# Cross attention: the first round of scores moved behind the last key tile of the half sequence before, and the last value projection behind tile 11

## What was changed

Round 0 of the scores of half `g + 2` is issued behind the turn of tile 12 of half `g`; before, it came behind the turn of tile 0 of half `g + 1`. The first one is issued ahead of the loop. VectorE's maxima of that round move in the same way, behind the move of tile 12, and each round waits for the turns of the tiles that it overwrites in `maps`. The last value projection of a half comes behind the turn of tile 11: in even halves it was behind tile 12, in odd halves (a projection of 65 keys) behind tile 9.

```diff
--- before.py
+++ after.py
@@ -289,8 +289,9 @@
 
 GROUPS = HALVES * NB
 K_AT = {1: 0, 4: 1, 7: 2, 10: 3}
-V_AT = [{3: 0, 6: 1, 9: 2, 12: 3}, {3: 4, 6: 5, 9: 6}]
-ROUND_AT = {0: 0, 2: 1, 4: 2, 6: 3}
+V_AT = [{3: 0, 6: 1, 9: 2, 11: 3}, {3: 4, 6: 5, 11: 6}]
+ROUND_AT = {2: 1, 4: 2, 6: 3}
+NEXT_ROUND_AT = KT - 1
 SUM_AT = 9
 LATE = 7
 FIRST_UNITS = 15
@@ -312,10 +313,13 @@
 def round_order():
 
     order = [("score", 0, c, j) for c in range(4) for j in range(4)]
+    order += [("score", 1, 0, j) for j in range(4)]
     for g in range(GROUPS):
         for t in range(KT):
             if t in ROUND_AT and g + 1 < GROUPS:
                 order += [("score", g + 1, ROUND_AT[t], j) for j in range(4)]
+            if t == NEXT_ROUND_AT and g + 2 < GROUPS:
+                order += [("score", g + 2, 0, j) for j in range(4)]
             if t == SUM_AT and g:
                 order.append(("sums", g - 1))
     order.append(("sums", GROUPS - 1))
@@ -537,6 +541,7 @@
                 k_unit(0, k)
             pe.wait_ge(set_up, 2)
             pe.wait_ge(project_free, FIRST_UNITS)
+            scores(1, 0)
             for g in range(GROUPS):
                 m, h = g // 2, g % 2
                 for t in range(KT):
@@ -545,6 +550,8 @@
                     turn(g, t)
                     if t in ROUND_AT and g + 1 < GROUPS:
                         scores(g + 1, ROUND_AT[t])
+                    if t == NEXT_ROUND_AT and g + 2 < GROUPS:
+                        scores(g + 2, 0)
                     if t in K_AT and m + 1 < NB:
                         k_unit(m + 1, 4 * h + K_AT[t])
                     if t in V_AT[h] and m + 1 < NB:
@@ -622,8 +629,8 @@
                 if chunk == 0 and j == 0:
                     if masked and g % 2 == 0:
                         dve.wait_ge(mask_ready, m + 1)
-                    after(dve, turned, KT * (g - 1))
                 if j == 0:
+                    after(dve, turned, KT * (g - 2) + min(BANK // P * (chunk + 1), KT))
                     dve.wait_ge(scored, 4 * g + chunk + 1)
                 nc.vector.tensor_tensor_reduce(
                     maps[b][:, j, cols], SC[j][:, 0:w], mf[m % 2][:, cols] if masked else none[:, 0:w], 1.0, NEG,
@@ -679,11 +686,16 @@
                 for j in range(4):
                     largest(0, chunk, j)
             negate(0)
+            for j in range(4):
+                largest(1, 0, j)
             for g in range(GROUPS):
                 m, h = g // 2, g % 2
                 for t in range(KT):
                     if t >= LATE:
                         move(g, t)
+                    if t == NEXT_ROUND_AT and g + 2 < GROUPS:
+                        for j in range(4):
+                            largest(g + 2, 0, j)
                     if t in ROUND_AT and g + 1 < GROUPS:
                         for j in range(4):
                             largest(g + 1, ROUND_AT[t], j)
```

## The program it belongs to

```python
q = split_heads(layernorm(x) @ Wq)            # 16 heads of 16 channels
k = split_heads(ctx @ Wk); v = split_heads(ctx @ Wv)   # 1601 keys
scores = einsum('bhqd,bhkd->bhqk', q, k)      # layer 1: / 4, + mask * -1e9, biases
out = einsum('bhqk,bhkd->bhqd', softmax(scores), v)
x = x + merge_heads(out) @ Wo
```

## The kernel as it stood

| | before |
|---|---|
| time, median of 3 runs | 2361.56 us (2360.01 to 2362.49) |
| the profiled execution: its own time, span | 2358.21 us, 2356.4 us |
| TensorE (PE) busy | 2071.3 us, 88% of the span |
| VectorE (DVE), ScalarE (ACT) busy | 1347.8 us, 1091.2 us |
| PE busy in 300 to 800 us (first cross attention) | 480.17 us |
| PE busy in 1400 to 1900 us (second) | 479.94 us |
| one maximum over 128x512 (DVE), mean there | 688 ns |
| the value projection of an odd half (PE, 423.17 to 423.95), its copy (DVE) | 0.78 us, 0.42 us |

### Profiler output for the unedited kernel

The page is one execution under the profiler, slowest core; times in us unless marked ns, Lnnn a source line. Parts: engine busy times, 40 slices in busy tenths (PEclk is TensorE's granted clock), DMA queues, the critical chain, the costliest instruction groups (busy, mean ns, idle before and its releaser), DMA issues. The chain is left out here.

```text
span 2356.4 us, 60046 instructions
## 1 busy us (share of the span) xinstructions
PE 2071.3 (88%) x25136; PEld 1579.9 (67%) x25136; DVE 1347.8 (57%) x3549; ACT 1091.2 (46%) x2087; POOL 474.8 (20%) x377
## 2 busy tenths in 40 slices
PE   6899999999999985567996899999999999997874
PEld 3677777777777762346994677777777777764453
DVE  4466666666666657834114466666666666663685
ACT  1644545554454543511321455554555554451681
POOL 2311112221111100211002333332223333200010
PEclk9999999999999997787998999999999999996857
DMA  2111111111111001032321311121211112100000
GB/s 87 40 47 30 30 30 30 39 33 45 30 30 30 17 2 54 1 107 99 115 100 47 83 44 53 45 61 44 58 44 44 53 46 61 30 2 21 1 1 25
DMA packets 62413, 103.60 MB, mean 44 GB/s; under 512 B 15417, under 2 KB 30914, under 8 KB 62146
## 3 DMA queue, kind: packets, MB, share of 16 engines
q1 hardware_dynamic: 62146, 99.76, 14.4%
HBM read 98.70 MB, written 1.05 MB: 42 GB/s over the span
## 5 line engine op out<-in xcount | busy, mean ns | idle before, releaser
L628 DVE CUSTOM_DVE_ANT_0 maps_d<-scores_d,mask_scaled_d 128x512 f32<-128x512 f32 (+1 forms) x512 | 263.6, 572 | 212.3 <-PE scores_d L491 205.1
L628 DVE CUSTOM_DVE_ANT_0 maps_a<-scores_a,no_mask_a 128x512 f32<-128x512 f32 (+1 forms) x512 | 263.6, 572 | 208.7 <-PE scores_a L491 208.7
L501 PE MATMUL turn_a<-const,maps_a 128*128 128x128 f32 (+1 forms) x1664 | 259.3, 282 | 21.3 <-DVE mapsT_a L656 15.4
L501 PE MATMUL turn_d<-const,maps_d 128*128 128x128 f32 (+1 forms) x1664 | 259.3, 282 | 21.3 <-DVE mapsT_d L656 15.3
L501 PEld LDWEIGHTS turn_d<-const,maps_d 128*128 128x128 f32 (+1 forms) x1664 | 184.3, 142 | 79.2 <-issue 30.2
L501 PEld LDWEIGHTS turn_a<-const,maps_a 128*128 128x128 f32 (+1 forms) x1664 | 184.2, 142 | 79.2 <-issue 30.2
L580 ACT ACTIVATE mapsT_a<-turn_a 128x512 f32<-128x512 f32 x224 | 129.7, 595 | 230.6 <-PE turn_a L501 230.5
L580 ACT ACTIVATE mapsT_d<-turn_d 128x512 f32<-128x512 f32 x224 | 129.7, 595 | 230.4 <-PE turn_d L501 230.3
L585 ACT ACTIVATE maps_a<-maps_a,neg_max_a 128x1024 f32<-128x1024 f32 (+1 forms) x256 | 222.0, 952 | 1.9 <-DVE neg_max_a L635 1.9
L585 ACT ACTIVATE maps_d<-maps_d,neg_max_d 128x1024 f32<-128x1024 f32 (+1 forms) x256 | 222.0, 952 | 1.9 <-DVE neg_max_d L635 1.9
L284 POOL CAST ctx_hi_a<-raw_a 128x1024 fp32r<-128x1024 f32 x64 | 55.0, 860 | 585.0 <-PE project_a L110 451.1
(11 more groups left out here) (395 smaller groups left out, 4409.0 us busy)
## 6 DMA issues: line engine op xcount, KB each, us to landing
raw_a<-in_ctxT SPq DMA_DIRECT2D x48, 512.0 KB, 3.9
raw_d<-in_ctxT SPq DMA_DIRECT2D x48, 512.0 KB, 3.9
w_c<-in_L_ffn_W SPq DMA_DIRECT2D x23, 1024.0 KB, 5.3
mask_scaled_d<-in_mask SPq DMA_DIRECT2D x32, 400.2 KB, 5.2
raw_a<-in_ctxT SPq DMA_DIRECT2D x16, 65.0 KB, 2.0
raw_d<-in_ctxT SPq DMA_DIRECT2D x16, 65.0 KB, 2.0
x<-in_x SPq DMA_DIRECT2D x1, 1024.0 KB, 5.8
Wk_c_b<-in_L_attn_Wk_c SPq DMA_DIRECT2D x1, 1024.0 KB, 7.0
```

The source lines that it names most:

```text
L501: ins = nc.tensor.transpose(TP[at % 2][0:r, P * j:P * j + P], maps[g % 2][:, j, P * t:P * t + r], chip.ident)
L628: nc.vector.tensor_tensor_reduce(maps[b][:, j, cols], SC[j][:, 0:w], mf[m % 2][:, cols] if masked else none[:, 0:w], 1.0, NEG, ALU.add, AL ...
```

## Timing with the edit

Change in run time: -1.2%.

The changed kernel took 2330.47 us (median of 4 runs, 2328.49 to 2334.52) against 2360.78 us (4 runs of the kernel before beside it). The ratio is 0.9875, with a 95% interval of 0.9858 to 0.9893: 30 us faster, where 14 were forecast. The profiled execution has a span of 2327.7 us.

The account below looks back on a forecast made before the run. TensorE was taken to set the pace in the cross attentions; 0.47 us gained less 0.25 lost per half, over 62 halves, gave about 14 us and 2348 us (2338 to 2360); 2377 us if round 1 still waits.

Parts of the forecast that it names:

- The reading of the wait: Round 1 of the scores: waits for banks held by round 0, not the key copy; 0.47 us a half goes.
- The stall at the end of the half: Turn of tile 12: value projection there waits for VectorE's key copy; about 0.2 us longer (even), 0.3 us lost (odd).
- the values of tile 12 would no longer wait: End of an odd half: the 0.20 us wait of tile 12's values goes.
- the sum: Per half sequence: 0.47 less 0.25 is 0.22 us gained; over 62 halves of two stages about 14 us.
- The first and the third term: First: round 1's wait, 0.47 us a half, goes; third: even stall about 0.2 us longer, odd turn near 427.8, not 427.24.

## Review

### Why the kernel became faster, and why the forecast was too small

**Main cause.** Round 1 of the scores waited, in every half sequence, for VectorE to finish the maxima of round 0, which hold the four score banks; with round 0 issued earlier that wait is gone, and TensorE's turns and values run in longer unbroken blocks. In a pair of half sequences of 51.47 us the lost wait is worth 1.00 us and the longer blocks 0.70 us, while the moved value projection starts 0.74 us later behind the turn of tile 11 than the turn of tile 12 did in its place. With the round moved alone the kernel took 2321.05 us against 2359.49; with the projection moved alone 2402.86. So the round gives everything, and the projection's new place takes some of it back.

**The reading of the wait was right.** The forecast held that round 1 waits for the banks and not for the key copy that the profile names. In the changed kernel round 1 starts at 374.97 us while that copy runs until 375.33. Issuing round 0 just one block earlier in its old half took the kernel from 2359.49 to 2325.22 us, with the wait all but gone and round 1 again ahead of the end of the copy.

**The stall at the end of the half was right.** The forecast let the moved value projection wait for the projection bank, behind VectorE's finish, a move and a key copy, longer than the turn of tile 12 had waited. It does: 0.66 us in an even half and 0.98 us in an odd one, where the turn had waited 0.37 and 0.52 us. It also held that the values of tile 12 would no longer wait for their move on VectorE. They do not, but this is the round's doing: with the projection moved alone they waited 0.20 us in odd halves, as before, and 0.45 us in even ones.

**The step that failed is the sum: it added up idle times.** The forecast took a gain of 0.22 us a half, 14 us in all, and so 2348 us; measured were 2330.47 us. It priced a wait by the idle shown beside it, and took the moved blocks as costing the same wherever they stand. Read from start to start of TensorE's blocks, one pair of halves in the first cross attention gives (us; odd half, even half):

| stretch of TensorE | before | after | per pair | forecast |
|---|---|---|---|---|
| turn of tile 2 to round 1 | 1.03, 1.03 | 0.53, 0.53 | -1.00 | -0.94 |
| turns of tiles 0 and 1, and round 0 | 2.07, 2.07 | 1.92, 1.92 | -0.30 | 0 |
| turn of tile 11 to the block behind it | 1.18, 1.03 | 1.64, 1.31 | +0.74 | +0.7 |
| values of tiles 10 to 12 | 1.21, 0.81 | 0.81, 0.81 | -0.40 | -0.2 |
| sum | | | -0.96 | -0.44 |

The pair fell from 51.47 to 50.49 us, 0.98 us (in the second cross attention, from a key projection to the second one behind it, from 51.50 to 50.51); some 29 steady halves in each of the two cross attentions make about 28 of the 30 us. The first and the third term, the two waits for VectorE, were within 0.06 us; in the third, 0.2 us forecast in an even half against 0.28 and 0.5 us in an odd one against 0.46 partly cancel. What was missing, 0.5 us a pair, is the price of breaking TensorE's stream. Before, round 0 stood between the turns of tiles 0 and 1 (0.59 + 1.07 + 0.41 us from block to block); now the two turns take 0.85 us together and the round 1.07 us behind tile 12, one change of shape less and 0.15 us less in each half. And the wait of the values of tile 12 in an odd half, 0.20 us by the profile, cost 0.40 us from start to start, because the block was cut in two.

**That a broken stream costs time without any wait was tested.** With the values of tile 12 put between the turns of tiles 0 and 1 of the changed kernel, the instructions and the waits stayed the same and the kernel took 2342.04 instead of 2330.47 us. In its timeline the two changes of shape that came in cost 0.28 us a half, 0.14 us each.

The Trainium skill states in "TensorEngine Tiling (Array Packing)", Key Properties, that changing the tiling mode drains TensorE. The traces agree in direction: a turn (on 128 rows by 128 columns) takes 0.41 us to the start of a projection of the same shape behind it (430.69 to 431.10), and 0.59 us to scores on 32 rows by 128 (429.03 to 429.62) or 0.58 us to values on 128 by 32 (427.24 to 427.82). Whether the drain is the reason, no run here shows. In "Perfetto Trace Analysis", Identifying the Most-Contended Engine, the Trainium skill says that the busy share of matmuls is not a good measure of how close a kernel is to roofline, because pipelined instructions look smaller in the trace. Here too busy time is a poor guide: TensorE's fell by 18.5 us with the same matmuls, and with the round moved alone by only 6.7 us (to 2064.6), though that kernel is the faster one.

**What stays off the forecast's account.** The last two halves of each cross attention have no projections for a next sequence to issue; neither their share of the gain nor that of the first halves was taken apart by a run.

### What to carry to other kernels

Where a filled bank set is emptied by another engine, count the work that the filling engine has between the starts of two fills against the time until the first one is emptied: 3.49 us against 3.84 us here, and 0.15 us more until the second fill started; moving the first fill ahead by one block of work closed the gap. Price a change of order on TensorE from start to start of its blocks, not from idle times, and keep blocks of one shape together. And test the parts of a two-part change alone: the moved projection cost 43 us by itself and 9 us in company.

### What the runs showed of the hardware

A wait on TensorE costs more than the idle that the profile shows beside it, since the end of the block ahead counts as busy: 0.20 us shown were 0.40 us from start to start (values of tile 12), 0.43 us were 0.50 us (round 1), 0.52 us were about 0.77 us (the turn of tile 12 in an odd half: 1.18 us behind the turn of tile 11, where a turn is followed by a projection after 0.41 us). Two more changes a half from a block of one shape to a block of another cost 0.28 us with no wait added, and one less gave back 0.15 us. A releaser that the profile names can also be one that merely ended at the same moment: the key copy ended at 408.65 and the last maximum at 408.64.
